# A two-layer mixture-of-experts and state-space kernel: the three big SBUF regions placed in another order

**Profile.** The page is one execution under the profiler, slowest core; times in us unless marked ns, Lnnn a source line. Parts: engine busy times, 40 slices in busy tenths (PEclk is TensorE's granted clock), DMA queues, the critical chain, the costliest instruction groups (busy, mean ns, idle before and its releaser), DMA issues.

```text
span 2361.8 us, 41282 instructions
## 1 busy us (share of the span) xinstructions
PE 2295.3 (97%) x16412; PEld 2023.3 (86%) x16412; DVE 1371.3 (58%) x3200; ACT 884.1 (37%) x1562; POOL 690.8 (29%) x534
## 2 busy tenths in 40 slices
PE   6999999999998999999999999999999999999997
PEld 6999998777788888888888888888999999777786
DVE  6767662222228777777777777778776763222221
ACT  5232221233327455554455555455322221233221
POOL 1244442112220332332332223231144444122121
PEclk9999999999999999999999999999999999999999
DMA  8876433989844111111111111104386622889948
GB/s 268 265 244 225 138 102 142 310 271 280 235 91 137 37 29 36 28 28 28 28 28 28 28 28 28 29 20 170 123 289 199 213 82 78 303 275 282 287 82 177
DMA packets 129279, 334.73 MB, mean 142 GB/s; under 512 B 24450, under 2 KB 45186, under 8 KB 118400
## 3 DMA queue, kind: packets, MB, share of 16 engines
q1 hardware_dynamic: 80592, 236.63, 28.2%
q0 software_dynamic: 48496, 95.46, 17.8%
HBM read 218.25 MB, written 172.77 MB: 166 GB/s over the span
## 4 chain that ended last, share of the span: by engine, by line
PE 87%; DMA 6%; DVE 4%; ACT 1%; issue 1%; DVEq 0%; POOL 0%; SPq 0%; ACTq 0%; POOLq 0%
PE m_p_ab L1666 4%; PE m_p_ab L1667 4%; PE m_p_ab L1668 4%; PE m_p_x L1668 3%; PE m_p_x L1667 3%; PE m_p_x L1666 3%; DMA out<-b_y,b_row_no 3%; PE p_up_a L757 3%; PE p_gate_a L757 3%; PE p_gate_a L758 2%; PE p_gate_a L759 2%; PE m_p_y L1786 2%; PE p_up_a L759 2%; PE p_up_a L758 2%; PE m_p_y L1787 2%; PE p_out_a L757 2%
## 5 line engine op out<-in xcount | busy, mean ns | idle before, releaser
L1982 DVE SCALAR_TENSOR_TENSOR m_xt<-m_ssm,m_convw,m_xt 128x256 f32<-128x256 f32 x384 | 219.0, 584 | 58.1 <-ACT m_ssm L1533 48.8
L495 POOL DMA_INDIRECT slot_rows<-a_hr,a_slot_now x128 | 128.3, 1002 | 147.0 <-PE p_gate_a L759 94.0
L495 POOL DMA_INDIRECT slot_rows<-b_hr,b_slot_now x128 | 128.5, 1004 | 146.2 <-PE p_gate_b L759 93.6
L1666 PE MATMUL m_p_ab<-m_ht_hi,m_wi_b_hi 128*128 128x256 f32 x576 | 161.5, 280 | 3.3 <-ACT m_ssm L1533 3.3
L1668 PE MATMUL m_p_ab<-m_ht_hi,m_wi_b_lo 128*128 128x256 f32 x576 | 159.6, 277 | 0.0
L1667 PE MATMUL m_p_ab<-m_ht_lo,m_wi_b_hi 128*128 128x256 f32 x576 | 159.5, 277 | 0.0
L757 PE MATMUL p_gate_a<-a_hts_hi,a_w_hi 128*128 128x256 f32 x512 | 150.2, 293 | 5.2 <-DVE a_hts_lo L1056 5.1
L757 PE MATMUL p_gate_b<-b_hts_hi,b_w_hi 128*128 128x256 f32 x512 | 148.0, 289 | 3.3 <-DVE b_hts_lo L1056 3.2
L1439 POOL TENSOR_TENSOR m_state_dec<-m_state,m_etot 128x1024 f32<-128x1024 f32 x31 | 74.0, 2387 | 255.2 <-ACT m_etot L1549 255.2
L757 PE MATMUL p_up_a<-a_hts_hi,a_w_hi 128*128 128x256 f32 x512 | 147.2, 288 | 0.0
L757 PE MATMUL p_up_b<-b_hts_hi,b_w_hi 128*128 128x256 f32 x512 | 147.1, 287 | 0.0
(11 more groups left out here) (376 smaller groups left out, 7372.3 us busy)
## 6 DMA issues: line engine op xcount, KB each, us to landing
a_ew<-in_ew SPq DMA_DIRECT2D x32, 1536.0 KB, 7.1
b_ew<-in_ew SPq DMA_DIRECT2D x32, 1536.0 KB, 7.2
after_ffn<-a_zeros POOLq DMA_DIRECT2D x6, 2048.0 KB, 9.3
out<-b_zeros POOLq DMA_DIRECT2D x6, 2048.0 KB, 10.2
slot_rows<-a_zeros POOLq DMA_DIRECT2D x1, 8336.0 KB, 39.6
a_rows<-slot_rows SPq DMA_DIRECT2D x32, 260.5 KB, 8.2
b_rows<-slot_rows SPq DMA_DIRECT2D x32, 260.5 KB, 8.2
m_x<-after_ffn SPq DMA_DIRECT2D x16, 512.0 KB, 3.6
```

Of the source, the lines that this page charges most:

```text
L495: g_.indirect_dma_start(out=xg, out_offset=bass.IndirectOffsetOnAxis(ap=slot_now[r % HR][:, at:at + 1], axis=0), in_=hr[r % HR][:, j, :], ...
L1666: t.matmul(out, l_hi, r_hi_, start=first, stop=False)
L1982: ins_ = v.scalar_tensor_tensor(xt[:, m, :], ssm[:, m, i:i + BM], convw[:, m, i:i + 1], xt[:, m, :], ALU.mult, ALU.add)
```

**Starting point.**

| what | value |
|---|---|
| median of 3 runs | 2361.47 us |
| the profiled execution | span 2361.8 us |
| TensorE (PE) busy | 2295.3 us, 97% of the span |
| TensorE weight loads (PEld) busy | 2023.3 us, 86% |
| VectorE busy | 1371.3 us, 58% |
| ScalarE busy | 884.1 us, 37% |
| GpSimd busy | 690.8 us, 29% |
| DMA traffic | 334.73 MB, mean 142 GB/s |

**Task.**

```python
x = x + 0.5 * ffn(layernorm(x), ...)       # stage a
x = x + attn(layernorm(x), ...)            # stage m: a state-space (SSD) block, T = 4096 rows of 512
x = x + 0.5 * ffn(layernorm(x), ...)       # stage b, the same weights as stage a

def ffn(flat, ...):                        # 64 experts, 4 a token, at most 64 tokens an expert
    out = scatter_add(w * down(silu(gate(xg)) * up(xg)))               # the routed experts
    sg = einsum('nd,sfd->nsf', flat, sh_gate_w)                        # the shared expert, 1024 wide
    su = einsum('nd,sfd->nsf', flat, sh_up_w)
    return out + einsum('nsf,sdf->nd', silu(sg) * su, sh_down_w)

def attn(x, ...):
    proj = rmsnorm(x) @ in_proj_w          # 512 -> 2312: gate, ssm_in, dt, B, C
    ssm_in = silu(conv4(ssm_in) + conv_bias)
    y = ssd_scan(...) + D * ssm_in
    return x + (y * silu(gate)) @ out_proj_w
```

**Change tried.** The regions keep their sizes and what lies in them; only their start addresses change. Counted from the first byte behind the constants, the weights lay at 0, the activations at 98,304 and the routed and state-space region at 148,288. Now the activations lie at 0, the routed and state-space region at 49,984 and the weights at 111,136.

```diff
-SHARED_AT = 2 * 4 * SHW
-HS_AT = SHARED_AT + 4 * CI * (CONV - 1 + BM)
-ROUTED_AT = HS_AT + 4 * (10 * 1024 + 5 * TILES + 6 * TR)
+HS_OF_SHARED = 4 * CI * (CONV - 1 + BM)
+SHARED_SIZE = HS_OF_SHARED + 4 * (10 * 1024 + 5 * TILES + 6 * TR)
+WEIGHTS_SIZE = 2 * 4 * SHW
+ROUTED_SIZE = 61152
+SHARED_AT = 0
+ROUTED_AT = SHARED_SIZE
+WEIGHTS_AT = ROUTED_AT + ROUTED_SIZE
+HS_AT = SHARED_AT + HS_OF_SHARED
...
-        sb = Region(nc, tag, c.first_byte)
+        sb = Region(nc, tag, c.first_byte + WEIGHTS_AT)
         w_hi, w_lo = sb("w_hi", [P, SHW], F32R), sb("w_lo", [P, SHW], F32R)
...
-        sb = Region(nc, "m", c.first_byte)
+        sb = Region(nc, "m", c.first_byte + WEIGHTS_AT)
         wi_b_hi = sb("wi_b_hi", [P, B_PIECES, KD, 2 * P], F32R)
         wo_hi = sb("wo_hi", [P, CI, D], F32R)
```

**Forecast.** The prediction took TensorE to bound the kernel and, with only addresses differing, summed the path's changes to 0 us: 2361.5 + 0 = 2361.5 us, between 2347 and 2376 us, with chance 0.52 of staying within 0.2%.

**Effect.** The kernel needs nearly the same time, 0.23% less.

| | before | after |
|---|---|---|
| median | 2362.81 us (12 runs) | 2357.61 us (12 runs) |
| ratio, 95% interval | | 0.9977 (0.9970 to 0.9985) |
| the profiled execution, span | 2361.8 us | 2353.0 us |

The new order is faster by 0.23%, some 5 us. The profiled execution of the changed kernel is the quickest of its twelve, so its trace shows 8.8 us where the medians show 5.2.

A forecast was written before the change was run, and what follows sets the result against it.

The forecast's parts named there:

- TensorE bounds the kernel: Whole kernel: TensorE is busy for 2295.3 of 2361.8 us and makes 87% of the chain of waits.
- no instruction, byte or wait is added: Whole kernel: same tiles overlay the same earlier tiles, same semaphores guard them, transfers start on the same events; only addresses differ.
- the sum of 0 us on the path: Path that sets the end: removed, added or moved work sums to 0 us, unless matmul price depends on operand location.
- the alignment of the weights: Weights' region moves 111,136 bytes, 32 over a multiple of 512; only engines' reads and writes of weights could feel it.
- The hint: Around 1040 us, matmuls on `wi_a` start 118 ns apart, on `wi_b` 113; operand addresses might set matmul price.
- a loss on `wi_b`: Some 2,304 `wi_b` matmuls at 5 ns more each: 11.5 us, hence 2373 us; slower by over 0.2% given 0.25.
- a gain in the feed-forward parts: 6,144 feed-forward matmuls gain some 2 or 3 ns: about 2346 us; faster by over 0.2% given 0.23.
- the full price: State-space part: 5 ns more on some 2,304 `wi_b` matmuls, 11.5 us, with nothing given back by waits.

**Why the prediction of no change was wrong.**

The forecast was 2361.5 us, within 0.2% of before as the likeliest case. The kernel came out at 0.9977 of its time (0.9970 to 0.9985), 5.2 us less by the medians. That time lies in the range that was given, 2347 to 2376 us, but the change is a real one and was forecast as none.

**Held: TensorE bounds the kernel, and no instruction, byte or wait is added.** TensorE is busy for 2295.8 us after and 2295.3 before, over the same 16,412 matmuls.

**Failed: the sum of 0 us on the path.** Nothing is added, so nothing is paid, said the prediction, unless the price of a matmul depends on where its operands lie; it put that price change at nothing in its sum. It is not nothing. The main cause of the measured time is that the time from one matmul's start to the next (the spacing) depends on the distance in SBUF between the two operands, modulo 256 bytes. Moving the regions changed that distance by 32 bytes (modulo 256), since the activations' and the routed region, which now lie ahead of the weights, take 111,136 bytes together, 32 more than a multiple. The gate and up matmuls of the feed-forward parts, whose activations lie in one buffer for even and one for odd blocks, went from 119.7 to 118.3 ns in even blocks (distance 0 to 224) and from 119.8 to 117.6 ns in odd ones (96 to 64). By the starts of the same matmuls this put the changed kernel 4.3 us ahead at 648 us of part a and gained it 4.1 us over part b, while the state-space part cost 2.2 us. With the order of the regions kept new and the weights moved down by 32 bytes, the gain was gone (ratio 0.9998, 0.9980 to 1.0017); with the old order and 224 unused bytes behind the weights it was there (0.9968, 0.9952 to 0.9985). No effect of the order itself shows.

**Failed: which bytes matter.** The prediction looked at the alignment of the weights and at multiples of 512. The kernel with the old order and 224 unused bytes has its weights at the old address and shows the spacings of the changed one all the same, within 0.2 ns. It is the distance between the operands that counts.

**The hint was read rightly and weighed wrongly.** The trace before showed 118 ns on `wi_a` and 113 ns on `wi_b`, two weight tiles of the state-space input projection that the same source lines read in the same block. The prediction set a loss on `wi_b` (slower, 2373 us) and a gain in the feed-forward parts (faster, 2346 us) against each other as two separate outcomes. Both happened in one kernel: `wi_b` went from 114.0 to 118.7 ns in the mean, as the case of the loss had it, and the feed-forward parts gained 1.4 to 2.2 ns where 2 to 3 had been put.

**Missed: the loss is paid by a wait.** 5 ns more on 2,304 matmuls were priced at 11.5 us. In the trace the spacings on `wi_b` that hold no wait add up to 10.4 us more and the output projection takes 1.8 us more, but the state-space part as a whole grew by 2.2 us. TensorE had waited 10.7 us there, fifteen times, for VectorE's `h`, and that wait shrank to 2.9 us. With only the distances of the state-space part changed the kernel took 1.0007 of its time (0.9994 to 1.0019), not the 1.005 of the full price. The gain in the feed-forward parts is mostly kept: up to 648 us the cheaper gate and up spacings are worth 4.1 of the 4.3 us, and in part b 5.0 us, of which about 1 us goes into longer waits. With only their distances changed, to 192 and 32 bytes and so to cheaper spacings than this change hits, the kernel took 0.9940 (0.9923 to 0.9956).

**The rest of the trace's 8.8 us lies mostly where part a goes over into part m.** The three sums above make 6.2 us, and the medians differ by 5.2 (3.5 to 7.1 by the interval of the ratio). By the starts of the same matmuls the changed kernel is 4.3 us ahead at 648 us, and 8.6 us ahead at 733 us. 0.7 us of this second step is cheaper spacing, 1.2 us is a shorter gap near 655 us, and 2.4 us is a stretch of low clock that the two executions have at different places. At the other end 1.8 us are lost again: the last matmul starts 10.6 us earlier, and the kernel ends 8.8 us earlier, as the time from it to the end is 16.0 us and was 14.3. The table of windows, before and then after (the third number from the end is the granted clock):

```profile
655.00:670.00 15.00, 11.29 (x62) 10.37 (x61) 2.09 (x4) 2.20 (x4) 3.13 (x2) 0.77 0.61 125
735.00:755.00 20.00, 16.18 (x110) 14.50 (x109) 14.13 (x33) 15.13 (x34) 0.00 (x0) 0.91 0.16 49
```

```profile
655.00:670.00 15.00, 14.71 (x110) 14.11 (x111) 3.09 (x6) 1.83 (x3) 3.08 (x2) 1.00 0.44 73
735.00:755.00 20.00, 15.88 (x92) 14.33 (x91) 16.78 (x37) 16.98 (x35) 0.00 (x0) 0.74 0.39 110
```

Before, the clock stood at its 1.2 GHz level from 659 to 666 us, soon after a gap of 4.1 us between two matmul starts at 657 us; after, that gap was 2.9 us, at 652 us, and the clock fell only early in the state-space part, from 740 to 750 us. That cost 2.3 us there, which a wait shorter by 2.4 us near 760 us made good again. In the seven traces the gap near 655 us measures 2.9 to 4.2 us and does not follow the distances; what sets it stays open.

**What to carry to other kernels.**

Where TensorE bounds a kernel and its operands are placed by hand, compute for each hot pair of tiles the distance modulo 256 bytes between what is loaded as weights and what streams, and try the eight multiples of 32. Here it cost at most 256 unused bytes and was worth 0.6 to 0.8%, against 0.2% for the reordering. Do not take a layout change for neutral until these distances are the same. And price a dearer or cheaper instruction only after looking for a wait on the same engine in the same loop: one that ends by another engine's work can take the first part of a loss.

**What the runs showed of the hardware that was not expected.**

For 128x256 float32r matmuls, each with its own load of 128 columns of weights, at a granted clock of 1.00, the seven traces give the spacing at every multiple of 32 of the distance modulo 256: 0: 119.7 ns, 32: 117.0, 64: 117.5, 96: 119.8, 128: 118.5 to 119.1, 160: 118.7, 192: 113.7 to 115.2, 224: 118.3. Some of these come from the feed-forward products and some from the state-space projection; at 192, where both were measured, they agree to 1.5 ns.

The distance does not fix the spacing alone. At 192 it settles within some ten matmuls either on an even 113 ns or on an even 118 ns, and which of the two changes from product to product. An even block of the kernel with the old order and only the feed-forward distances changed shows both:

```profile
100.85 0.28 PE L757 MATMUL p_gate_a<-a_hts_hi,a_w_hi 128*128 128x256 f32 x1
...
106.20 0.28 PE L759 MATMUL p_up_a<-a_hts_hi,a_w_lo 128*128 128x256 f32 x1
...
131.68 0.28 PE L757 MATMUL p_gate_a<-a_hts_hi,a_w_hi 128*128 128x256 f32 x1
...
137.21 0.28 PE L759 MATMUL p_up_a<-a_hts_hi,a_w_lo 128*128 128x256 f32 x1
```

Both stretches are 47 spacings long; the first takes 5.35 us, 114 ns each, the second 5.53 us, 118 ns each. Of the 115 unbroken stretches of ten spacings or more in the even blocks of that kernel, 72 end on 113 ns and 43 on 118. At 64 the lower value turns up as well, in 6 of 114 stretches after the change. What picks between the two stays open.

At 128 the spacing runs in a cycle of five (122, 120, 119, 115, 118 ns). The cycle looks like two streams of reads that drift against each other, but no run here took one of the streams away, so that the load of the weights collides with the moving operand is argued and not shown. Before the change the mean gate and up spacing of each of the sixteen blocks of part a lies between 119.5 and 120.0 ns, while VectorE is busy for 17% of the time in some and 72% in others and the DMA share goes from 0.22 to 0.93, which speaks against the neighbours' traffic.

The Trainium skill, TensorE: Matmul & The Clock Gate, section Step-by-step: what each phase is for, says that TensorE has two independent read ports and that loading the next weights steals no read bandwidth from the running matmul. By that rule one would expect the distance between the operands to be worth nothing; the runs show up to 6 ns in 120 for this shape, though not that the loads are the cause. The same page's section Back-to-back issue gap gives 262 cycles for an isolated matmul of 256 columns, 109 ns at 2.4 GHz as an estimate from it; the best steady spacing in these traces is 113 ns.
